# Zero matmuls in the start-up chain, the first weight tile in halves, four copies moved to GpSimd and a shallower weight prefetch in an eight-core recommendation kernel

## The chip, the cores and the metric

One Trainium2 chip, all eight of its cores. The batch of 2048 rows is split over the cores, 256 rows each; every core reads all weights. The metric is the device time in microseconds of the slowest core.

## The reference

For each batch row there are 40 fields of 8 numbers (320 columns). They go through a batch normalisation, `x = (emb - mean) * rsqrt(var + eps) * weight + bias`, which gives `V0`. A squeeze-and-excite step takes the mean of each field's 8 numbers, passes it through two small matrices with ReLU (40 to 5 to 40) and multiplies each field by its gate, which gives `Vse`. For both `Vse` and `V0`, every field is multiplied by one 8x8 matrix, and the product of each pair of fields (780 pairs, 8 numbers each) is formed: `t[:, i] * V[:, j]`. Laid side by side that is a feature row of 12,480 numbers. A network follows:

```python
h = relu(h @ d_w1.T + d_b1)      # 12480 -> 1024
h = relu(h @ d_w2.T + d_b2)      # 1024 -> 512
out = sigmoid(h @ d_w3.T + d_b3) # 512 -> 1
```

All data is fp32. The first layer holds nearly all of the work: 12,480 x 1024 weights, 51 MB.

## The kernel before

Features lie on the partitions, the batch on the free axis. The 12,480 features are cut into 98 tiles (`TILES`, `NT` = 98) of 128 rows each (one has 64). Phase 0 holds the products of `V0`, phase 1 those of the gated `Vse`. A tile is either a "cross" of two groups of 8 fields, in one of 8 rotations of the left group, or a "within" tile of pairs inside groups. The left operand of a rotated cross tile is a copy of `t_tab` (the projected fields), shifted by c times 8 partitions by DMA into the ring `left`; the operands of a within tile are copied into the ring `within`.

For each tile n, the following happens:

- GpSimd's queue loads 128x1024 weights (512 KB) into `wraw`, a ring of 6 (line 392). It waits on `w_lo`, so that it runs `ahead` tiles before VectorE: `min(6, 3 + n // 4)`. Tile 0 is loaded by SP (line 337).
- ScalarE rounds the weights to fp32r, `whi` (`round_w`, line 404), and the feature tile to `phi` (`round_feature`, line 412). `whi`, `wlo`, `praw`, `phi` and `plo` are rings of 4, freed by `tile_done` of TensorE.
- VectorE forms the product `praw` (line 509, or 504 for one form), and the low parts `wlo = wraw - whi` (`split_w`, line 513) and `plo = praw - phi` (`split_feature`, line 521).
- TensorE runs, for each of the two batch tiles `bt` of 128 rows and each half h of 512 columns, three matmuls into the same PSUM bank: phi x whi (line 693), phi x wlo (696), plo x whi (699). That is twelve matmuls of 512 columns a tile. Tile 0 has its own function, `layer1_first` (line 661), with all hi x hi products first, then plo x whi, then phi x wlo.

The order of the work is written out by hand for each engine, with semaphores between them. VectorE's loop is `split_w(n)`, `split_feature(n)`, `product(n + 1)`; ScalarE's is `round_w(n)`, `round_feature(n)`.

The start-up chain is the part around the change. SP loads `head` (normalisation constants, the 8x8 matrix, masks; line 336), weight tile 0 (337), then x of blocks 2 to 4 (338); ScalarE's queue loads x of blocks 0 and 1 (427). VectorE makes var + eps (559) and the block-diagonal matrix `diag` (560); ScalarE takes the root (431); four small VectorE steps give the scale (564 to 571, signalled by `bn_step` and `scaled`). VectorE centres (`centre`, 552) and normalises (`normalize`, 556) blocks 0 and 1. TensorE has in the meantime run eight matmuls on a zeroed tile (line 743) and waits for `diag_ready`; then `project` (738) multiplies block 0 and block 1 with `diag`. VectorE multiplies the result out of PSUM with x for tile 0 (582 and 509), then makes `plo` (521), centres block 2, and makes `wlo` of tile 0 (513). ScalarE copies the projections to `t_tab` (`copy_t`, 416, signalled by `t_ready`). After tile 0 TensorE projects block 2 and runs the squeeze (644), then tile 1. The excite step (651) follows tile 8.

SP's queue goes on with `load_left(0, 1)` (line 310): for this first rotation, `SPLIT_ROTATION`, the copies come straight from `t_tab`, eight of them in two pieces per run, because `t_twice` (line 290, a doubled copy for later rotations) is not there yet. Then it loads `t_twice`, the first within tile and so on. The relevant lines of VectorE's and ScalarE's start are:

```python
            split_feature(0)
            dve.wait_ge(x_in[1], 16)
            centre(2)
            split_w(0)
            centre(4)
            product(1)
            centre(3)
```

The last three tiles are run for batch tile 0 first, then batch tile 1; the second and third layers follow at the end.

Of the kernel before, what the change touches and what calls it, by code (L numbers as in the profile page):

```python
# [20 lines left out]
BANK = 512  # L21
HALVES = HID1 // BANK
# [79 lines left out]
def build():  # L102
# [100 lines left out]
    x_in = [sem(f"x_in{part}") for part in range(2)]  # L203
# [11 lines left out]
    w_first = sem("w_first")  # L215
# [20 lines left out]
    def left_dmas(ph, c):  # L236
        return 8 if (ph, c) == SPLIT_ROTATION else 4
# [37 lines left out]

    with ctx, nc.Block() as block:

        @block.sync
        def _(sp):
# [7 lines left out]
            def load_twice(ph):  # L287
                for copy in range(2):
                    for odd in range(2):
                        sp.dma_start(t_twice[copy * HALF:(copy + 1) * HALF, ph, :, odd, :],  # L290
                                     t_tab[odd * HALF:(odd + 1) * HALF, ph, 0:2, :]).then_inc(twice_in[ph], 16)

            def load_left(ph, c):
                slot, signal = left_slot(ph, c), left_in[left_slot(ph, c)]
                at = shifted.index((ph, c))
                if at >= LEFT_RING:

                    sp.wait_ge(products, crosses[shifted[at - LEFT_RING]][-1] + 1)
                for h, g, j, n in sorted(LEFT_RUNS, key=lambda run: run[1] < 2):

                    if (ph, c) == SPLIT_ROTATION:
                        sp.wait_ge(t_ready, T_ORDER.index(g // 2) + 1)
                        runs = [(0, group_rows(t_tab, ph, g, c * EMB, HALF - c * EMB)),
                                (HALF - c * EMB, group_rows(t_tab, ph, g, 0, c * EMB))]
# [32 lines left out]
            sp.dma_start(wraw[:, 0, :], w1[0]).then_inc(w_first, 16)  # L337
            sp.dma_start(v_tab[:, 0, 2:, :], x_rows[:, 2:, :]).then_inc(x_in[1], 16)

# [41 lines left out]
        @block.gpsimd  # L381
        def _(pool):
            nc.gpsimd.memset(ones[:].bitcast(f32), 1.0).then_inc(b2_cleared, 1)
            nc.gpsimd.memset(b2_parts[:].bitcast(f32), 0.0).then_inc(b2_cleared, 1)
            for n in range(1, NT):

                ahead = min(W_RAW, 3 + n // 4)
                if 1 <= n <= 2:
                    pool.wait_ge(x_in[n - 1], 16)
                if n >= ahead:  # L390
                    pool.wait_ge(w_lo, n - ahead + 1)
                pool.dma_start(wraw[:, n % W_RAW, :], w1[n]).then_inc(w_in[n % W_RAW], 16)  # L392

        @block.scalar
        def _(act):
            def round_w(n):
                if n == 0:
                    act.wait_ge(w_first, 16)
                else:
                    act.wait_ge(w_in[n % W_RAW], 16 * (n // W_RAW + (n % W_RAW > 0)))  # L400
# [31 lines left out]
            round_w(0)  # L432
# [5 lines left out]
            round_w(1)  # L438
            normalize(4)
            round_feature(1)  # L440
# [37 lines left out]
        def _(dve):  # L478
            def product(n):
                tile, rows = TILES[n], rows_of(n)  # L480
                if tile[0] == "cross":
                    _, ph, c, j, blk = tile
                    if n == 0:
                        dve.wait_ge(t_psum, 1)
                    elif c == 0:
                        if ph == 0:
                            dve.wait_ge(t_ready, 2)
                    else:
                        dve.wait_ge(left_in[left_slot(ph, c)], left_count(ph, c))
                    if ph == 0:  # L490
# [19 lines left out]

            def split_w(n):
                dve.wait_ge(w_hi, n + 1)
# [75 lines left out]
            split_w(0)  # L588
            centre(4)
            product(1)  # L590
# [49 lines left out]
        def _(pe):  # L640
# [13 lines left out]
            def layer1_first():  # L654
# [3 lines left out]
                def products(p_part, w_part, start):  # L658
                    for bt in range(BTILES):
                        for h in range(HALVES):  # L660
# [4 lines left out]
                products(phi, whi, True)  # L665
                pe.wait_ge(p_lo, 1)
                products(plo, whi, False)
                pe.wait_ge(w_lo, 1)
                return products(phi, wlo, False)

            def layer1(n, bt):
# [22 lines left out]
                pe.wait_ge(w_lo, n + 1)  # L694
# [7 lines left out]
            def tile_ready(n):  # L702
                pe.wait_ge(w_hi, n + 1)
                pe.wait_ge(p_hi, n + 1)
                if rows_of(n) == HALF or n == NT - 1:
                    pe.wait_ge(w_lo, n + 1)
# [35 lines left out]
            for _ in range(WARM_UP):  # L742
                nc.tensor.matmul(bank[:, SQUEEZE, :], idle[:, 0:P], idle[:], start=True, stop=True)  # L743
            pe.wait_ge(diag_ready, 1)
            project(0)
            project(1)
            for n in range(NT - SPLIT):
# [112 lines left out]
```

## Time and profile before

| What | Value |
|---|---|
| Time, three timed runs | 298.54, 319.44 and 341.07 us; median 319.44 us |
| Time of the profiled execution | 298.29 us |
| Its span on the slowest core, first to last instruction | 296.7 us |
| Spans of the eight cores | 295.2 to 296.7 us |
| TensorE busy on the slowest core | 289.7 us, 98% |
| VectorE, ScalarE, GpSimd busy | 207.7, 148.9, 52.0 us |
| HBM read | 55.34 MB, 187 GB/s over the span |

The profile is of one execution. PE is TensorE's matmuls, PEld its weight loads, DVE VectorE, ACT ScalarE, POOL GpSimd and SP SyncE; a q behind a name is that engine's queue of DMA issues. A line L392 is line 392 of the code. Times are microseconds from the start of the span, durations of single instructions are in ns in grouped rows. Matmuls overlap one another, so the distance of their starts says more than the duration of one. What stands in square brackets is the idle time of the engine just before, and what ended it.

### The profile page before, as it was taken

Reading aid. Unit: us, or ns where it says so; the run is one execution under the profiler, and the core shown is the slowest. Engines: PE = TensorE matmul, PEld = TensorE weight load, DVE = VectorE, ACT = ScalarE, POOL = GpSimd, SP = SyncE. Lnnn points to the kernel's source line nnn. Section 1 sums busy time; section 2 is a strip of 40 time slices with the busy share of each in tenths; the row PEclk is TensorE's granted clock in tenths of the full one; section 3 lists DMA queues with packets and bytes.
Section 4 is the critical chain, followed back from the end, with each engine's and each line's share of the span. In section 5 each row is a group of like instructions: output and inputs, shape, how many; then the busy total and the mean of one; then the engine's idle time right before and its main releaser. Section 6 shows DMA issues by size and latency. Waiting matters only on the chain.

```text
span 296.7 us, 5167 instructions; the slowest of 8 cores (295.2 to 296.7 us)
## 1 busy us (share of the span) xinstructions
PE 289.7 (98%) x1288; PEld 236.7 (80%) x1288; DVE 207.7 (70%) x351; ACT 148.9 (50%) x225; POOL 52.0 (18%) x103
## 2 busy tenths in 40 slices
PE   4899999999999999999999999999999999999996
PEld 1668888888888888888888888888888888888885
DVE  3867879776677667667767677667699967775342
ACT  2567637545544554454455544554776565443110
POOL 1222312212211221122122221221122112100000
PEclk9999999999999999999999999999999999999999
DMA  7599999999999999987968994866956555600000
GB/s 170 173 277 322 303 304 275 313 320 269 317 299 338 292 283 291 286 280 208 291 222 256 306 317 157 296 219 191 268 199 204 178 195 205 205 10 0 0 2 1
DMA packets 30546, 67.09 MB, mean 226 GB/s; under 512 B 4911, under 2 KB 16310, under 8 KB 30518
## 3 DMA queue, kind: packets, MB, share of 16 engines
q0 software_dynamic: 13968, 50.86, 54.2%
q1 hardware_dynamic: 16406, 15.64, 20.0%
q8 instruction: 12, 0.20, 0.3%
q10 hardware_dynamic: 144, 0.26, 0.3%
q14 instruction: 16, 0.13, 0.2%
HBM read 55.34 MB, written 0.00 MB: 187 GB/s over the span
## 4 chain that ended last, share of the span: by engine, by line
PE 96%; DMA 1%; DVE 1%; issue 0%; ACT 0%; DVEq 0%; ACTq 0%
PE bank L693 29%; PE bank L696 29%; PE bank L699 29%; PE bank L661 2%; DMA head<-head_rows 1%; PE bank L727 1%; PE bank L729 1%; PE bank L728 1%; PE bank L738 1%; PE bank L718 1%; PE bank L644 0%; PE bank L688 0%; PE bank L687 0%; PE bank L689 0%; PE bank L681 0%
## 5 line engine op out<-in xcount | busy, mean ns | idle before, releaser
L513 DVE TENSOR_TENSOR wlo<-wraw,whi 128x1024 fp32r<-128x1024 f32 x98 | 120.0, 1225 | 63.8 <-ACT whi L404 63.6
L404 ACT ACTIVATE whi<-wraw 128x1024 fp32r<-128x1024 f32 x98 | 103.9, 1060 | 105.5 <-PE bank L699 101.3
L699 PE MATMUL bank<-whi,plo 128*128 128x512 f32 x380 | 117.1, 389 | 0.0
L693 PE MATMUL bank<-whi,phi 128*128 128x512 f32 x380 | 117.0, 389 | 0.0
L696 PE MATMUL bank<-wlo,phi 128*128 128x512 f32 x380 | 117.0, 389 | 0.0
L392 POOL DMA_DIRECT2D wraw<-w x97 | 51.3, 529 | 204.0 <-DVE wlo L513 196.5
L693 PEld LDWEIGHTS bank<-whi,phi 128*128 128x128 f32 x380 | 71.2, 188 | 15.1 <-issue 0.4
L699 PEld LDWEIGHTS bank<-whi,plo 128*128 128x128 f32 x380 | 71.3, 188 | 14.9
L696 PEld LDWEIGHTS bank<-wlo,phi 128*128 128x128 f32 x380 | 71.3, 188 | 14.8
L412 ACT ACTIVATE phi<-praw 128x256 fp32r<-128x256 f32 x97 | 39.0, 402 | 10.6 <-DVE praw L509 9.2
L521 DVE TENSOR_TENSOR plo<-praw,phi 128x256 fp32r<-128x256 f32 x97 | 40.7, 419 | 0.2 <-DVE praw L509 0.2
L509 DVE TENSOR_TENSOR praw<-left,v_tab 128x256 f32<-128x256 f32 x70 | 29.3, 419 | 0.1
L472 ACT ACTIVATE h1hi<-bank 128x512 fp32r<-128x512 f32 x4 | 2.2, 596 | 12.6 <-PE bank L718 12.6
L727 PE MATMUL bank<-w2hi,h1hi 128*128 128x256 f32 (+1 forms) x24 | 7.8, 325 | 0.0
L728 PE MATMUL bank<-w2lo,h1hi 128*128 128x256 f32 (+1 forms) x24 | 7.7, 319 | 0.0
L729 PE MATMUL bank<-w2hi,h1lo 128*128 128x256 f32 (+1 forms) x24 | 7.6, 318 | 0.0
L509 DVE TENSOR_TENSOR praw<-within 128x256 f32<-128x256 f32 (+1 forms) x18 | 7.5, 419 | 0.0
L622 DVE SCALAR_TENSOR_TENSOR h1lo<-bank,h1hi 128x512 fp32r<-128x512 f32 x4 | 2.6, 687 | 5.7 <-ACT h1hi L472 5.7
L606 DVE TENSOR_TENSOR w2lo<-w2raw,w2hi 128x512 fp32r<-128x512 f32 x8 | 5.5, 685 | 0.0
L743 PE MATMUL bank<-idle 128*128 128x512 bf16 x8 | 3.6, 628 | 1.9 <-DVE idle L545 1.9
L738 PE MATMUL bank<-v_tab,diag 128*128 128x256 f32 x6 | 2.6, 571 | 2.8 <-DVE v_tab L556 2.8
L619 DVE TENSOR_TENSOR h<-bank,b1s 128x512 f32<-128x512 f32 x4 | 2.6, 686 | 3.4 <-PE bank L689 3.4
(78 smaller groups left out, 78.0 us busy)
## 6 DMA issues: line engine op xcount, KB each, us to landing
wraw<-w POOLq DMA_DIRECT2D x97, 512.0 KB, 7.0
left<-t_twice SPq DMA_DIRECT2D x26, 128.0 KB, 6.3
w2raw<-w SPq DMA_DIRECT2D x8, 256.0 KB, 11.4
left<-t_twice SPq DMA_DIRECT2D x26, 64.0 KB, 6.5
t_twice<-t_tab SPq DMA_DIRECT2D x8, 128.0 KB, 7.4
within<-t_tab SPq DMA_DIRECT2D x10, 56.0 KB
within<-v_tab SPq DMA_DIRECT2D x10, 56.0 KB
wraw<-w SPq DMA_DIRECT2D x1, 512.0 KB, 5.7
```

The source lines that it names most:

```text
L392: pool.dma_start(wraw[:, n % W_RAW, :], w1[n]).then_inc(w_in[n % W_RAW], 16)
L404: nc.scalar.activation(whi[:, n % W_RING, :], wraw[:, n % W_RAW, :], ACT.Copy).then_inc(w_hi, 1)
L412: nc.scalar.activation(phi[0:rows, n % P_RING, :], praw[0:rows, n % P_RING, :], ACT.Copy).then_inc(p_hi, 1)
L509: nc.vector.tensor_tensor(praw[0:rows, n % P_RING, :], a, b, ALU.mult).then_inc(products, 1)
L513: nc.vector.tensor_tensor(wlo[:, n % W_RING, :], wraw[:, n % W_RAW, :], whi[:, n % W_RING, :].bitcast(f32), ALU.subtract).then_inc(w_lo, 1)
L521: nc.vector.tensor_tensor(dst, praw[0:rows, slot, :], phi[0:rows, slot, :].bitcast(f32), ALU.subtract).then_inc(p_lo, 1)
L693: nc.tensor.matmul(h1_bank(bt, h), whole, w[0][h], start=False, stop=False)
L696: nc.tensor.matmul(h1_bank(bt, h), whole, w[1][h], start=False, stop=False)
L699: last = nc.tensor.matmul(h1_bank(bt, h), lo, w[0][h], start=False, stop=False)
L727: nc.tensor.matmul(dst, hi, w2hi[:, k, cols], start=k == 0 and not last_columns(bt, part), stop=False)
L728: nc.tensor.matmul(dst, hi, w2lo[:, k, cols], start=False, stop=False)
L729: last = nc.tensor.matmul(dst, lo, w2hi[:, k, cols], start=False, stop=k == KT2 - 1)
```

## The change

- Zero matmuls: the warm-up becomes a helper, `keep_busy`. Behind the warm-up, TensorE waits for `bn_root`, then for the three steps of `bn_step`, `scaled` and the first `centred`, and runs one zero matmul after each: 512 columns, or 256 for the three steps. Two more of 256 columns stand behind the two projections.
- The first weight tile is loaded, rounded and split in two halves of 512 columns, with semaphores of their own (`w_first[h]`, `w_half`, `w_half_lo`). `layer1_first` goes over the halves in its outer loop and waits for each half. `w_hi` and `w_lo` now count from tile 1 on, so all waits on them are one lower.
- Input x: SP loads block 2 alone, then waits for the second half of weight tile 0, then loads blocks 3 and 4 (`x_in[2]`).
- Left copies: of the eight copies of the first rotation, SP issues the four that read the first projected block pair; GpSimd issues the other four behind `t_ready` 2, signalled by `left_split`, ahead of weight tile 4.
- Prefetch: `ahead` becomes `min(6, 4 + n // 12)`. Weight tile 2 waits for the second half of tile 0 to land, weight tile 3 for blocks 3 and 4 of x. GpSimd's two memsets move behind weight tile 12.
- Order: VectorE makes `product(1)` before it centres blocks 4 and 3; ScalarE rounds feature tile 1 before it normalises block 4.

```diff
+    def split_runs(ph, c, g):
+        return [(0, group_rows(t_tab, ph, g, c * EMB, HALF - c * EMB)), (HALF - c * EMB, group_rows(t_tab, ph, g, 0, c * EMB))]
 # SP
             def load_twice(ph):
+                if ph == 0:
+                    sp.wait_ge(t_ready, 2)
...
                     if (ph, c) == SPLIT_ROTATION:
-                        sp.wait_ge(t_ready, T_ORDER.index(g // 2) + 1)
+                        if g // 2 != T_ORDER[0]:
+                            continue
+                        sp.wait_ge(t_ready, 1)
+                        runs = split_runs(ph, c, g)
...
-            sp.dma_start(wraw[:, 0, :], w1[0]).then_inc(w_first, 16)
-            sp.dma_start(v_tab[:, 0, 2:, :], x_rows[:, 2:, :]).then_inc(x_in[1], 16)
+            for h in range(HALVES):
+                cols = slice(h * BANK, (h + 1) * BANK)
+                sp.dma_start(wraw[:, 0, cols], w1[0][:, cols]).then_inc(w_first[h], 16)
+            sp.dma_start(v_tab[:, 0, 2, :], x_rows[:, 2, :]).then_inc(x_in[1], 16)
+            sp.wait_ge(w_first[HALVES - 1], 16)
+            sp.dma_start(v_tab[:, 0, NATURAL:, :], x_rows[:, NATURAL:, :]).then_inc(x_in[2], 16)
 # GpSimd
-            nc.gpsimd.memset(ones[:].bitcast(f32), 1.0).then_inc(b2_cleared, 1)
-            nc.gpsimd.memset(b2_parts[:].bitcast(f32), 0.0).then_inc(b2_cleared, 1)
+            def load_split_left():
+                ph, c = SPLIT_ROTATION
+                pool.wait_ge(t_ready, 2)
+                for h, g, j, n in LEFT_RUNS:
+                    if g // 2 == T_ORDER[1]:
+                        for r0, src in split_runs(ph, c, g):
+                            rows = src.shape[0]
+                            dst = left[h * HALF + r0:h * HALF + r0 + rows, left_slot(ph, c), j:j + n, :]
+                            pool.dma_start(dst, src.unsqueeze(1).to_broadcast([rows, n, NB])).then_inc(left_split, 16)
             for n in range(1, NT):
-                ahead = min(W_RAW, 3 + n // 4)
-                if 1 <= n <= 2:
-                    pool.wait_ge(x_in[n - 1], 16)
-                if n >= ahead:
-                    pool.wait_ge(w_lo, n - ahead + 1)
+                ahead = min(W_RAW, 4 + n // 12)
+                if n == 1:
+                    pool.wait_ge(x_in[0], 16)
+                if n == 2:
+                    pool.wait_ge(w_first[HALVES - 1], 16)
+                if n == 3:
+                    pool.wait_ge(x_in[2], 16)
+                if n == ahead:
+                    load_split_left()
+                    pool.wait_ge(w_half_lo, HALVES)
+                if n > ahead:
+                    pool.wait_ge(w_lo, n - ahead)
                 pool.dma_start(wraw[:, n % W_RAW, :], w1[n]).then_inc(w_in[n % W_RAW], 16)
+                if n == 2 * W_RAW:
+                    nc.gpsimd.memset(ones[:].bitcast(f32), 1.0).then_inc(b2_cleared, 1)
+                    nc.gpsimd.memset(b2_parts[:].bitcast(f32), 0.0).then_inc(b2_cleared, 1)
 # ScalarE
-            round_w(0)
+            for h in range(HALVES):
+                cols = slice(h * BANK, (h + 1) * BANK)
+                act.wait_ge(w_first[h], 16)
+                nc.scalar.activation(whi[:, 0, cols], wraw[:, 0, cols], ACT.Copy).then_inc(w_half, 1)
...
+            round_feature(1)
             normalize(4)
-            round_feature(1)
 # VectorE
+            def split_first():
+                for h in range(HALVES):
+                    cols = slice(h * BANK, (h + 1) * BANK)
+                    dve.wait_ge(w_half, h + 1)
+                    last = nc.vector.tensor_tensor(wlo[:, 0, cols], wraw[:, 0, cols], whi[:, 0, cols].bitcast(f32), ALU.subtract)
+                    last.then_inc(w_half_lo, 1)
...
             centre(2)
-            split_w(0)
+            split_first()
+            product(1)
+            dve.wait_ge(x_in[2], 16)
             centre(4)
-            product(1)
             centre(3)
 # TensorE
-                def products(p_part, w_part, start):
-                    for bt in range(BTILES):
-                        for h in range(HALVES):
+                def products(p_part, w_part, start, ready=None):
+                    for h in range(HALVES):
+                        if ready:
+                            pe.wait_ge(ready, h + 1)
+                        for bt in range(BTILES):
...
-            for _ in range(WARM_UP):
-                nc.tensor.matmul(bank[:, SQUEEZE, :], idle[:, 0:P], idle[:], start=True, stop=True)
-            pe.wait_ge(diag_ready, 1)
+            def keep_busy(times, cols=BANK):
+                for _ in range(times):
+                    nc.tensor.matmul(bank[:, SQUEEZE, 0:cols], idle[:, 0:P], idle[:, 0:cols], start=True, stop=True)
+            keep_busy(WARM_UP)
+            pe.wait_ge(bn_root, 1)
+            keep_busy(1)
+            for step in (2, 3, 4):
+                pe.wait_ge(bn_step, step)
+                keep_busy(1, HALF_BANK)
+            pe.wait_ge(scaled, 1)
+            keep_busy(1)
+            pe.wait_ge(centred, 1)
+            keep_busy(1)
             project(0)
             project(1)
+            keep_busy(2, HALF_BANK)
```

## Rows read from the trace of the kernel before

**Rows 1.** The page of the slowest core: busy times.
```profile
PE 289.7 (98%) x1288; PEld 236.7 (80%) x1288; DVE 207.7 (70%) x351; ACT 148.9 (50%) x225; POOL 52.0 (18%) x103
```

**Rows 2.** Cores: us from first to last instruction, mean granted clock.
```profile
core 3: 296.0 us, clock 1.000
...
core 5: 296.7 us, clock 1.000
```

**Rows 3.** The chain that ended last, core 5: start us, us, what.
```profile
30.77 0.45 PE bank L693 x2
...
32.13 0.45 PE bank L693 x2
```

**Rows 4.** Timeline of PE, core 5: start us, us, engine, line, count.
```profile
1.87 3.57 PE L743 MATMUL bank<-idle 128*128 128x512 bf16 x8 [1.87 <-DVE idle L545]
8.21 2.05 PE L738 MATMUL bank<-v_tab,diag 128*128 128x256 f32 x4 [2.77 <-DVE v_tab L556]
10.08 2.04 PE L661 MATMUL bank<-whi,phi 128*128 128x512 f32 x4
...
13.63 1.41 PE L661 MATMUL bank<-wlo,phi 128*128 128x512 f32 x4
14.87 0.59 PE L738 MATMUL bank<-v_tab,diag 128*128 128x256 f32 x2
...
16.88 0.73 PE L693 MATMUL bank<-whi,phi 128*128 128x512 f32 x2
```

**Rows 5.** Windows, core 0: engines' busy us, granted clock, DMA share, GB/s.
```profile
7.00:8.00 1.00, 0.26 (x1) 0.29 (x2) 0.80 (x3) 0.68 (x1) 0.00 (x0) 1.00 0.86 244
...
10.00:11.00 1.00, 1.00 (x4) 0.81 (x3) 1.00 (x2) 0.82 (x3) 0.43 (x1) 0.50 0.05 21
```

**Rows 6.** Timeline of PE, core 3: first projection, first tile, a later stall.
```profile
7.11 0.67 PE L738 MATMUL bank<-v_tab,diag 128*128 128x256 f32 x2 [1.67 <-DVE v_tab L556]
...
11.44 1.17 PE L661 MATMUL bank<-wlo,phi 128*128 128x512 f32 x4 [0.62 <-DVE wlo L513]
...
14.45 0.72 PE L693 MATMUL bank<-whi,phi 128*128 128x512 f32 x2
...
28.93 0.70 PE L693 MATMUL bank<-whi,phi 128*128 128x512 f32 x2 [0.36 <-ACT phi L412]
```

**Rows 7.** Timeline of DVE, core 7: the head has landed.
```profile
5.78 0.17 DVE L559 TENSOR_SCALAR bn_work<-head 128x5 f32<-128x5 f32 x1 [3.34 <-DMA head<-head_rows]
```

**Rows 8.** Timeline of all engines, core 5, 5 to 20 us.
```profile
5.60 0.17 DVE L559 TENSOR_SCALAR bn_work<-head 128x5 f32<-128x5 f32 x1 [3.16 <-DMA head<-head_rows]
...
9.74 0.53 POOL L392 DMA_DIRECT2D wraw<-w  x1 [3.15 <-DMA v_tab<-x_rows]
...
10.82 6.76 SPq L310 DMA_DIRECT2D left<-t_tab  x8
11.10 1.22 DVE L513 TENSOR_TENSOR wlo<-wraw,whi 128x1024 fp32r<-128x1024 f32 x1
...
12.11 1.04 ACT L404 ACTIVATE whi<-wraw 128x1024 fp32r<-128x1024 f32 x1
...
12.87 1.07 POOL L392 DMA_DIRECT2D wraw<-w  x2 [2.60 <-DVE wlo L513]
...
17.62 2.82 SPq L290 DMA_DIRECT2D t_twice<-t_tab  x4
```

**Rows 9.** Page, part 5: pieces of 512 columns on ACT and DVE.
```profile
L472 ACT ACTIVATE h1hi<-bank 128x512 fp32r<-128x512 f32 x4 | 2.2, 596 | 12.6 <-PE bank L718 12.6
...
L606 DVE TENSOR_TENSOR w2lo<-w2raw,w2hi 128x512 fp32r<-128x512 f32 x8 | 5.5, 685 | 0.0
```

**Rows 10.** Issues by line of core 5, the two input loads.
```profile
v_tab<-x_rows SPq DMA_DIRECT2D x1, 384.0 KB, 7.2
...
v_tab<-x_rows ACTq DMA_DIRECT2D x1, 256.0 KB, 4.2
```

**Rows 11.** The weight ring's tile, core 5, first 95 us.
```profile
DMA to landing us min/median/max: 3.4/8.3/9.8
```

More of the change, by code:

```diff
@@ L21 @@
 BANK = 512
+HALF_BANK = BANK // 2
 HALVES = HID1 // BANK
@@ L202, in build @@
     head_in, se_in, ident_in, tail_in, w2_in = (sem(n) for n in ("head_in", "se_in", "ident_in", "tail_in", "w2_in"))
-    x_in = [sem(f"x_in{part}") for part in range(2)]
+    x_in = [sem(f"x_in{part}") for part in range(3)]
+    left_split = sem("left_split")
     warm_set, idle_set = sem("warm_set"), sem("idle_set")
@@ L214, in build @@
     w_in = [sem(f"w_in{s}") for s in range(W_RAW)]
-    w_first = sem("w_first")
+    w_first = [sem(f"w_first{h}") for h in range(HALVES)]
+    w_half, w_half_lo = sem("w_half"), sem("w_half_lo")
     products, p_hi, p_lo = sem("products"), sem("p_hi"), sem("p_lo")
@@ L236, in left_dmas @@
     def left_dmas(ph, c):
-        return 8 if (ph, c) == SPLIT_ROTATION else 4
+        return 4
     def within_dmas(tile):
@@ L301, in load_left @@
                     if (ph, c) == SPLIT_ROTATION:
-                        sp.wait_ge(t_ready, T_ORDER.index(g // 2) + 1)
-                        runs = [(0, group_rows(t_tab, ph, g, c * EMB, HALF - c * EMB)),
-                                (HALF - c * EMB, group_rows(t_tab, ph, g, 0, c * EMB))]
+                        if g // 2 != T_ORDER[0]:
+                            continue
+                        sp.wait_ge(t_ready, 1)
+                        runs = split_runs(ph, c, g)
                     else:
@@ L396, in round_w @@
             def round_w(n):
[L397 to L400, printed above, removed]
+                act.wait_ge(w_in[n % W_RAW], 16 * (n // W_RAW + (n % W_RAW > 0)))
                 if n >= W_RING:
@@ L489, in product @@
                         dve.wait_ge(left_in[left_slot(ph, c)], left_count(ph, c))
+                        if (ph, c) == SPLIT_ROTATION:
+                            dve.wait_ge(left_split, 64)
                     if ph == 0:
@@ L509, in product @@
                 nc.vector.tensor_tensor(praw[0:rows, n % P_RING, :], a, b, ALU.mult).then_inc(products, 1)
+            def split_first():
[4 more added lines that the diff above has]
+                    last.then_inc(w_half_lo, 1)
             def split_w(n):
-                dve.wait_ge(w_hi, n + 1)
+                dve.wait_ge(w_hi, n)
                 nc.vector.tensor_tensor(wlo[:, n % W_RING, :], wraw[:, n % W_RAW, :], whi[:, n % W_RING, :].bitcast(f32),
@@ L663, in products @@
                     return last
-                products(phi, whi, True)
+                products(phi, whi, True, w_half)
                 pe.wait_ge(p_lo, 1)
                 products(plo, whi, False)
-                pe.wait_ge(w_lo, 1)
-                return products(phi, wlo, False)
+                return products(phi, wlo, False, w_half_lo)
             def layer1(n, bt):
@@ L693, in layer1 @@
                     nc.tensor.matmul(h1_bank(bt, h), whole, w[0][h], start=False, stop=False)
-                pe.wait_ge(w_lo, n + 1)
+                pe.wait_ge(w_lo, n)
                 for h in range(HALVES):
@@ L702, in tile_ready @@
             def tile_ready(n):
-                pe.wait_ge(w_hi, n + 1)
                 pe.wait_ge(p_hi, n + 1)
+                if n:
+                    pe.wait_ge(w_hi, n)
                 if rows_of(n) == HALF or n == NT - 1:
-                    pe.wait_ge(w_lo, n + 1)
+                    pe.wait_ge(w_lo, n)
                     pe.wait_ge(p_lo, n + 1)
```

## The prediction

> **What bounds the kernel now.** I read the busy times first: PE is busy 289.7 us of a span of 296.7, 98% [rows 1], so nothing but PE's start, its clock and its tail can move the end. The chain of waits is then read for the pace: two pieces of line 693 follow one another at 30.77 and 32.13, so one half of the batch (six matmuls of 512 columns) takes 1.36 us, a matmul 0.227 us and a whole feature tile 2.72 us [rows 3]. That pace is that of the 2.4 GHz level: 512 columns in 0.227 us. The timeline of PE shows when this pace starts: tile 1 at 16.88 us on core 5 [rows 4]. From there to the end of the span are 296.7 - 16.88 = 279.8 us. All that the change touches lies before that point, or in the supply of weights shortly after it.
>
> Before 16.88 core 5 does: eight zero matmuls (1.87, 3.57 us in all), 2.77 us of idling, four halves of projections at 8.21, and from 10.08 the twelve matmuls of tile 0. The first eight of these twelve take 13.63 - 10.08 = 3.55 us, 0.44 us each, the last four 14.87 - 13.63 = 1.24, or 0.31 each [rows 4]. 0.44 us for 512 columns is the 1.2 GHz level. The record of core 5 has the clock at 1.00 nevertheless; on core 0 the windows do show it: granted clock 1.00 at 7 to 8 us, after PE sat idle, and 0.50 at 10 to 11 us, with PE busy throughout [rows 5]. Core 3 is the counter-example: its head row landed early, PE was idle only 1.67 us, its projections took 0.67 us a pair, and it stood at tile 1 at 14.45 [rows 6].
>
> Yet core 3, 2.43 us ahead of core 5 at tile 1, ends only 0.7 us ahead (296.0 against 296.7) [rows 2]: 296.0 - 14.45 = 281.55, which is 1.7 us more than core 5 needs. The timeline shows such a loss at 28.93: PE waits for a feature tile whose rounding on ScalarE is queued behind the rounding of a late weight tile [rows 6]. So a PE that starts earlier can run into the weights. That is the second limit.
>
> **The change part by part, on the path.** The chain's head: L559 runs when the head has landed; on core 5 it is at 5.60 and the projection at 8.21, 2.61 us later [rows 8, 4]. The latest of these rows is core 7's at 5.78 [rows 7], so its projection comes at 8.39. Nothing in the change shortens these BN steps.
>
> *Zero matmuls.* Added are three of 512 and five of 256 columns. Each depends on the step that PE would have waited for anyway. At 0.44 us for a cold 512 the one behind `centred` ends about 0.1 us before the projection is ready (first centre at about 7.13 + 0.41, projection at 8.21); the two of 256 behind the projections lie beside VectorE's product of tile 0. Cost on the path: 0 to 0.4 us (both of the latter cold), I take 0.1. Gain: with the clock at the upper level for all twelve, eight times 0.44 - 0.227 = 1.7, and four times 0.31 - 0.227 = 0.33, about 2.0 us. The bounds are 0 (it stays at 1.2 GHz) and 2.0.
>
> *First weight tile in halves, low half by columns.* ScalarE's rounding of the first tile is done at about 8.4, ahead of the need at 10; halves of 0.60 us [rows 9] change nothing there, bar cores where the weights land late. The low part is one VectorE instruction of 1.22 us from 11.10 to 12.32 on core 5 [rows 8]. A warm PE would want it 8 x 0.227 = 1.8 us after its first matmul. Core 3 shows that: 0.62 us of waiting [rows 6]. In halves of 0.69 us [rows 9], with the matmuls now ordered by columns, PE can start after the first; the whole 0.62 us is covered, to within 0.1.
>
> Together, from core 3, whose clock stayed up: projection at 7.11 to tile 1 at 14.45 is 7.34 us, less 0.62 is 6.72 us. Core 7: 8.39 + 6.72 + 0.1 = 15.2. Core 5: 8.21 + 6.72 = 14.9 instead of 16.88, 1.95 us less, which agrees with the 2.0 above.
>
> *The input split, and the waits it adds.* Blocks 3 and 4 of x (256 KB) are now issued behind a wait of SP for the second half of the weights, at about 7.2 instead of 2.4. VectorE waits for them before two centrings and the low part of weight tile 1, and GpSimd before weight tile 3. The same size landed in 4.2 us on ScalarE's queue, the old load of 384 KB in 7.2 us [rows 10]. With 4.2 they land at about 11.9, when VectorE is still at the low part of tile 0: no cost. With 7.2 they land at 14.9; two centrings (0.33 us each in sequence) and 1.22 us follow, the low part is there at 16.8, and PE wants it at 14.9 + 0.45 = 15.4: 1.4 us. I take 0, as the row of the same size says; both ends are kept. Behind SP's wait are se2, the left copies and t_twice, none needed before 11.
>
> *Four copies by GpSimd.* SP took 6.76 us for the eight, waits included, and only then issued t_twice at 17.62 [rows 8]; now t_twice comes some 3 us earlier, which no one waits for yet. GpSimd pays: it waits for the second t copy (about 11.9), issues four copies and then weight tile 4. No such copy stands on GpSimd's queue; its weight issues take 0.53 us [rows 8], SP's copies 6.76 / 8 = 0.85, so 2.1 to 3.4 us. Weight tile 4 is issued at 14.6 to 15.8 instead of 13.4 [rows 8]. Landing takes 3.4 to 9.8 us, median 8.3 while up to six tiles are under way [rows 11]; with two ahead of it I take 6. It lands at 20.6 to 21.8, is rounded (1.04 us) by 21.7 to 22.9, and PE wants it at 14.9 + 3 x 2.72 = 23.1. Cost 0 with 0.2 to 1.4 us to spare; with 8.3 us of landing and the later issue, 24.1 + 1.1 - 23.1 = 2.1 us. Tile 2 gains instead: issued at about 7.3, not 9.74 [rows 8].
>
> *Fetched less far ahead.* With four tiles ahead the loop is landing + 1.04 + 1.22 us against 4 x 2.72 = 10.9, so landing may take 8.6 us. Up to tile 11 that holds; from 12 there are five (11.3 us allowed), from 24 six. Fewer tiles under way should shorten landing. Before tile 8 the old rule was also four or three. The losses of core 3 [rows 6] can come back: 0 to 1.7 us; I take 0.1 for a core that starts at 15.2. GpSimd's two memsets move behind issue 12; GpSimd idles most of the span [rows 1], cost nothing.
>
> The DMA page of the Trainium skill ("DMA: Bandwidth & Descriptors", section "Issuing engines are not separate DMA queues") says that moving issues to another engine saves only issuing time, since all run on the same engines. By it the four copies gain nothing for the weights' bytes; my sum has no such gain either, and the rule takes away the hope of one.
>
> The page "SBUF — State Buffer", section "SBUF: two separate sides", speaks against the move: GpSimd can't write descriptors while VectorE runs certain two-port operations. In the rows, GpSimd's issues of 12.87 stand at 0.53 us each beside a VectorE that is busy [rows 8]. By the rule each of the four copies could wait out a 0.41 us centring, 0.8 us for the two centrings left then, and weight tile 4 would still be in time by my lower bound.
>
> **Sum.** Tile 1 at 15.2 on the latest core, + 279.8 = 295.0; + 0.3 for a core whose clock still falls for part of the stretch (bounds 0 to 1.7); + 0.1 of supply (0 to 2.1) = 295.4 us span. The profiled execution took 298.29 us with a span of 296.7, 1.6 us around it: 297.0 us. The three timed runs lie between 298.54 and 341.07 with a median of 319.44; the profiled execution agrees with the lowest, and I forecast against these two: 1.3 us or 0.4% less.
>
> **Rivals.**
> 1. The clock does not hold. Before the projection stand 3 x 0.23 + 3 x 0.11 = 1.0 us of zero matmuls in a gap of 2.8 us (2.0 at the lower level), which may be too thin. For it: on core 5 it was low after 3.57 us of warm-up. Against it: PE then had 2.77 us without any work [rows 4]. Then only the halves count, and a cold PE wants the low part late anyway: 298.3, no change.
> 2. The gain is given back to the weights. For it: core 3, of 2.43 us ahead, kept 0.7 [rows 2, 6]. Against it: weight tile 2 is issued 2.4 us earlier. Given back 1.3 us: 298.3.
> 3. Slower. Place: GpSimd's queue between tiles 4 and 11. If landing stays at the 9.8 us of the longest row, the loop takes 9.8 + 2.3 = 12.1 instead of 10.9 us for four tiles, 0.3 us a tile, 2.4 us for eight, and weight tile 4 adds 2.1 us less the 1 us to spare: 297.0 + 3.5 = 300.5. It decides from landings above 8.6 us. Against it: landings were that long with more tiles under way.
> 4. A larger gain: the smaller first loads let the head and x land earlier, by 1.5 us (core 3's L559 was 1.1 us earlier than core 5's, since its projection was [rows 6, 4]), and all clocks hold: 295.0.
>
> **Chances.** Forecast 0.52, rival 1 0.15, rival 2 0.16, rival 3 0.10, rival 4 0.07. The likeliest case alone spans 295.9 to 298.0. The range reaches rivals 1 and 2, all of rival 4 but its lower side, and all of rival 3 but its upper: 295.0 to 300.2, with some 0.04 left out below and 0.08 above, and the rest of 0.2 for what I do not see. 2% is 6 us, about what a measurement of this kernel can tell from no change. None of the cases comes near it: it would take over twice the whole gain to be had before tile 1, or landings of 10 us far beyond tile 11. Faster by over 2%: 0.03; within 2%: 0.93; slower: 0.04.
>
> **What would show it.** In the changed profile: the twelve matmuls of tile 0 at 0.23 us each on every core, granted clock 1.00 from 6 to 16 us; no wait for `wlo` in tile 0; tile 1 at 15.2 or before on the latest core; weight tile 4 issued before 15.8 and landed before 22; landings below 8.6 us for tiles 4 to 11; no PE idle between tile 1 and tile 20; end of span less start of tile 1 at 279.8. The forecast is wrong if tile 1 stays beyond 16, or if that last difference grows beyond 281.

## The result and the profile after

The changed kernel is slower: the ratio of its time to that of before is 1.0088, 95% interval 1.0054 to 1.0123. In the three runs that this compares it took 300.12 to 303.15 us; the profiled execution took 302.38 us with a span of 300.8 us. 298.29 x 1.0088 is 300.9 us, where 297.0 had been forecast, with a range up to 300.2. The medians over all timed runs, 311.55 and 309.7 us, hold disturbed runs of both kernels and are left aside.

The change moved the time the other way than forecast. The page and the table of cores (span and granted clock):

```profile
span 300.8 us, 5203 instructions; the slowest of 8 cores (295.9 to 300.8 us)
...
PE 292.1 (97%) x1296; PEld 236.4 (79%) x1296; DVE 208.2 (69%) x352; ACT 149.8 (50%) x226; POOL 54.4 (18%) x107
```

```profile
core 1: 295.9 us, clock 1.000
...
core 5: 298.7 us, clock 0.994
core 6: 300.8 us, clock 0.994
core 7: 296.7 us, clock 1.000
```

All cores of before ended between 295.2 and 296.7 us; now they lie between 295.9 and 300.8. TensorE is still 97% busy, so the page alone does not show the loss. The timeline of PE does. Core 5, the slowest of before [rows 4]:

```profile
7.16 1.44 PE L781 MATMUL bank<-v_tab,diag 128*128 128x256 f32 x4
...
8.79 1.17 PE L704 MATMUL bank<-whi,phi 128*128 128x512 f32 x4
...
10.72 1.13 PE L704 MATMUL bank<-wlo,phi 128*128 128x512 f32 x4
11.69 0.59 PE L781 MATMUL bank<-v_tab,diag 128*128 128x256 f32 x2
...
13.69 0.73 PE L735 MATMUL bank<-whi,phi 128*128 128x512 f32 x2
16.48 0.70 PE L738 MATMUL bank<-wlo,phi 128*128 128x512 f32 x2 [2.05 <-DVE wlo L553]
```

In this code line 781 is the projection (738 before), 704 tile 0 (661), 735, 738 and 741 the three matmuls of a tile (693, 696, 699). The twelve matmuls of tile 0 start between 8.79 and 11.69: 0.24 us each, where they took 0.44 and 0.31. Tile 1 starts at 13.69, not at 16.88, 3.2 us earlier. Over the eight cores it starts at 13.5 to 15.5 us (14.5 to 16.9 before). The first part of the plan worked. But the last line shows PE waiting 2.05 us for the low part of weight tile 1 (`wlo`, made by VectorE), in the middle of tile 1. Core 6 waits longer, and later again:

```profile
13.95 0.74 PE L735 MATMUL bank<-whi,phi 128*128 128x512 f32 x2
16.03 0.70 PE L738 MATMUL bank<-wlo,phi 128*128 128x512 f32 x2 [1.34 <-DVE wlo L553]
...
27.12 0.70 PE L735 MATMUL bank<-whi,phi 128*128 128x512 f32 x2 [2.56 <-ACT phi L440]
28.03 1.13 PE L738 MATMUL bank<-wlo,phi 128*128 128x512 f32 x2 [0.21 <-DVE wlo L553]
28.96 1.05 PE L741 MATMUL bank<-whi,plo 128*128 128x512 f32 x2
...
31.52 0.63 PE L741 MATMUL bank<-whi,plo 128*128 128x512 f32 x2
```

Two long waits of 1.34 and 2.56 us are named. What follows the second is not named as a wait: from 28.03 to 31.52 stand eight matmuls, 0.44 us each. The windows of core 6 show why (columns as in [rows 5]):

```profile
23.00:24.00 1.00, 1.00 (x6) 0.80 (x5) 0.00 (x0) 0.00 (x0) 0.00 (x0) 1.00 1.12 317
24.00:27.00 3.00, 0.56 (x3) 0.14 (x1) 0.34 (x1) 1.36 (x2) 0.00 (x0) 1.00 0.94 320
...
29.00:30.00 1.00, 1.00 (x4) 0.81 (x3) 1.00 (x2) 0.94 (x3) 0.00 (x0) 0.50 0.60 141
...
32.00:33.00 1.00, 1.00 (x6) 0.82 (x5) 0.70 (x1) 1.00 (x3) 0.00 (x0) 1.00 0.71 190
```

PE was busy for 0.56 of 3 us from 24 to 27, and the granted clock is 0.50, the 1.2 GHz level, from 29 to 30 and 1.00 again from 32. The eight matmuls cost 3.49 - 8 x 0.227 = 1.7 us more than at the 2.4 GHz level. Core 5 has the same after its 2.05 us. So the wait of 2.56 us, with the lower clock behind it, costs 4.3.

A measure for all cores is the way from the start of tile 1 to the excite step behind tile 8. Undisturbed it takes 21.9 us; what exceeds 22.0 us counts as lost:

| Kernel | start of tile 1, cores | excite step, cores | lost between, cores |
|---|---|---|---|
| before | 14.5 to 16.9 | 37.2 to 38.8 | 1.5 on core 3, 0.4 or less on the others |
| after | 13.5 to 15.5 | 37.9 to 42.9 | 0.5 to 7.0, all eight |

From the excite step to the end of the span core 5 of before takes 296.7 - 38.8 = 257.9 us, core 6 of after 300.8 - 42.9 = 257.9. The other cores of both profiles take 257.9 to 258.2. Nothing is gained or lost after tile 8; the prefetch depth that differs from tile 8 on is thereby nearly out of the question already.

The chain of waits of core 6 names the cause (start us, us, what):

```profile
2.01 5.00 DMA wraw<-w
7.08 6.83 DMA v_tab<-x_rows
13.96 0.49 issue
14.46 0.52 POOL wraw L420
15.02 1.57 POOL left L405 x3
17.40 7.97 DMA wraw<-w
25.50 1.06 ACT whi L432
26.66 1.24 DVE wlo L553
28.03 1.13 PE bank L738 x2
```

It is to be read from the top: the second half of weight tile 0 lands at 7.0; only then does SP issue blocks 3 and 4 of x, which take 6.83 us; only then does GpSimd issue weight tile 3 (14.46) and, behind it, the four left copies (15.02); only then weight tile 4, at 17.40, which takes 8 us to land. On ScalarE it is rounded at 25.50, and PE, done with tile 3 at about 24.5, stands. PE's row names `phi`, the feature tile, because ScalarE rounds that one only behind the weights (26.47, below). Before, core 5 issued weight tile 4 at 13.4 [rows 8]; on the eight cores it went from 11.7 to 13.4 us to 14.6 to 17.8. The same landing of x also holds VectorE:

```profile
9.57 3.44 SPq L320 DMA_DIRECT2D left<-t_tab  x4
...
14.01 0.73 DVE L592 TENSOR_SCALAR v_tab<-v_tab,head 128x256 f32<-128x256 f32 x2 [2.33 <-DMA v_tab<-x_rows]
...
14.67 1.22 DVE L553 TENSOR_TENSOR wlo<-wraw,whi 128x1024 fp32r<-128x1024 f32 x1
...
17.40 1.13 POOL L420 DMA_DIRECT2D wraw<-w  x2
...
25.50 1.06 ACT L432 ACTIVATE whi<-wraw 128x1024 fp32r<-128x1024 f32 x1 [4.65 <-DMA wraw<-w]
26.47 0.40 ACT L440 ACTIVATE phi<-praw 128x256 fp32r<-128x256 f32 x1
```

The two centrings (592) start at 14.01 and the low part of weight tile 1 (553) at 14.67, when PE has wanted it since 14.4.

Not every core has a late x. On core 7 it lands at 11.1 us, and weight tile 4 is issued at 14.60; it lands 7.8 us later, and PE waits all the same:

```profile
14.60 1.14 POOL L420 DMA_DIRECT2D wraw<-w  x2
...
24.13 0.70 PE L735 MATMUL bank<-whi,phi 128*128 128x512 f32 x2 [1.17 <-ACT phi L440]
```

### The profile page after: what moved, and what is told of

It is laid out like the page before. It is cut to its first block, busy times and chain, and to the rows that moved or that the text cites. A ratio compares the mean times of both kernels' runs of the same rounds, so it can differ in the third digit from the quotient of the medians.

```text
span 300.8 us, 5203 instructions; the slowest of 8 cores (295.9 to 300.8 us)
## 1 busy us (share of the span) xinstructions
PE 292.1 (97%) x1296; PEld 236.4 (79%) x1296; DVE 208.2 (69%) x352; ACT 149.8 (50%) x226; POOL 54.4 (18%) x107
## 4 chain that ended last, share of the span: by engine, by line
PE 90%; DMA 7%; POOL 1%; issue 1%; DVE 1%; ACT 0%; SPq 0%; DVEq 0%; ACTq 0%; POOLq 0%
PE bank L738 28%; PE bank L741 28%; PE bank L735 28%; DMA wraw<-w 4%; DMA v_tab<-x_rows 2%; PE bank L770 1%; PE bank L772 1%; PE bank L771 1%; POOL left L405 1%; PE bank L761 1%; DVE wlo L553 0%; ACT whi L432 0%; PE bank L729 0%; PE bank L730 0%; PE bank L731 0%
## 5 line engine op out<-in xcount | busy, mean ns | idle before, releaser
L553 DVE TENSOR_TENSOR wlo<-wraw,whi 128x1024 fp32r<-128x1024 f32 x97 | 118.8, 1225 | 67.8 <-ACT whi L432 67.8
L432 ACT ACTIVATE whi<-wraw 128x1024 fp32r<-128x1024 f32 x97 | 102.8, 1060 | 114.9 <-PE bank L741 94.8
L741 PEld LDWEIGHTS bank<-whi,plo 128*128 128x128 f32 x380 | 71.8, 189 | 15.2
L788 PE MATMUL bank<-idle 128*128 128x512 bf16 (+1 forms) x16 | 6.1, 536 | 1.9 <-DVE idle L585 1.9
L788 PEld LDWEIGHTS bank<-idle 128*128 128x128 bf16 x16 | 1.8, 120 | 5.5 <-issue 5.4
## 6 DMA issues: line engine op xcount, KB each, us to landing
w2raw<-w SPq DMA_DIRECT2D x8, 256.0 KB, 11.4
```

The source lines that it names most:

```text
L553: nc.vector.tensor_tensor(wlo[:, n % W_RING, :], wraw[:, n % W_RAW, :], whi[:, n % W_RING, :].bitcast(f32), ALU.subtract).then_inc(w_lo, 1)
L741: last = nc.tensor.matmul(h1_bank(bt, h), lo, w[0][h], start=False, stop=False)
```

## The experiments

Theory A: weight tile 4 is issued too late, because the wait for x and four copies stand ahead of it on GpSimd's queue, and x itself is issued late. Rival B: the DMA engines are full in any order, so who starts earlier waits longer. Others stand with the runs. "Core median" is the median of all cores' spans over the runs compared, a steadier number than the slowest core; it is 297.2 us for the changed kernel (three runs). The experiments ran in three groups, each beside runs of before: 295.95 us for before in the first (no zero matmuls, copies on SP, x not held back, zero matmuls alone), 296.05 in the second (copies behind tile 5, later wait for x, old prefetch, copies on SP with x not held back) and 295.9 in the last (the other three). All ratios are to before. The ranges of waits are those of the profiled execution.

### Without the zero matmuls

```diff
-            pe.wait_ge(bn_root, 1)
-            keep_busy(1)
...
-            pe.wait_ge(centred, 1)
-            keep_busy(1)
+            pe.wait_ge(diag_ready, 1)
             project(0)
             project(1)
-            keep_busy(2, HALF_BANK)
```

> The changed kernel without its zero matmuls. Theory A (the late issue of weight tile 4, behind the wait for blocks 3 and 4 of x and four copies on GpSimd, sets when PE may go on): tile 1 starts 1 to 2.5 us later on most cores, but the excite step comes at 39 to 43 us as in the changed kernel, and the time stays within 0.5 us of it, some 300.5. Rival B (the DMA engines are full in any order, so whoever starts earlier only waits longer): the same here. Rival C (the zero matmuls themselves cost something, power or clock): the time falls back to 298.3.

Ratio 1.0039 (1.0021 to 1.0058), core median 297.0. PE on core 4:

```profile
8.48 2.05 PE L781 MATMUL bank<-v_tab,diag 128*128 128x256 f32 x4 [3.04 <-DVE v_tab L596]
10.46 2.05 PE L704 MATMUL bank<-whi,phi 128*128 128x512 f32 x4
...
13.94 1.10 PE L704 MATMUL bank<-wlo,phi 128*128 128x512 f32 x4
...
16.88 0.73 PE L735 MATMUL bank<-whi,phi 128*128 128x512 f32 x2
```

The first eight matmuls of tile 0 are at 0.44 us each again (10.46 to 13.94), and tile 1 is back at 16.88; over the cores it starts at 14.7 to 16.9. The losses up to the excite step shrink to 0 to 3.1 us, the excite step comes at 37.8 to 40.5 us. The core median did not move (297.2 to 297.0): for the typical core the weights, not PE's start, set the end. The ratio is 0.0049 lower, some 1.5 us, where theory A had expected at most 0.5 us and an excite step at 39 us or later: that part of the expectation missed, though the intervals of the two ratios overlap narrowly (1.0058 and 1.0054). A likely reason, argued and not shown, is that the longest waits fall on cores that start early, of which there are fewer here. Theory A and rival B both allow for waits that depend on the start; rival C (back to before) falls, as 1.0 lies outside the interval.

### All eight copies on SP

```diff
-        return 4
+        return 8 if (ph, c) == SPLIT_ROTATION else 4
...
-                        if g // 2 != T_ORDER[0]:
-                            continue
-                        sp.wait_ge(t_ready, 1)
+                        sp.wait_ge(t_ready, T_ORDER.index(g // 2) + 1)
...
-                    load_split_left()
...
-                            dve.wait_ge(left_split, 64)
```

> The changed kernel with all eight left copies on SP again. Theory A: weight tile 4 is issued 2.4 us earlier on each core (13.0 to 15.4 instead of 15.4 to 17.8), the wait of PE before tile 4 (0.4 to 2.6 us) goes on nearly all cores, the time falls by 1.5 to 2 us to about 299. Rival B: weight tile 4 lands no earlier than before, the excite step stays at 39 to 43 us and the time at 300.5.

Ratio 0.9984 (0.9959 to 1.0008), core median 295.45. With this one part undone the ratio is 1.0% below that of the changed kernel, and the core median 0.6%. GpSimd and PE on core 6, which again has a late x:

```profile
7.54 0.57 POOL L417 DMA_DIRECT2D wraw<-w  x1 [1.85 <-DMA wraw<-w]
14.64 1.05 POOL L417 DMA_DIRECT2D wraw<-w  x2 [6.53 <-DMA v_tab<-x_rows]
16.61 0.53 POOL L417 DMA_DIRECT2D wraw<-w  x1 [0.93 <-DVE wlo L548]
```

```profile
16.20 1.13 PE L733 MATMUL bank<-wlo,phi 128*128 128x512 f32 x2 [1.74 <-DVE wlo L548]
```

Weight tiles 3 and 4 go out together at 14.64 and 15.2, 2.2 us earlier for tile 4. PE's wait at tile 4 is gone, and no other core waits more than 0.3 us there; what stays is the wait in tile 1 (1.74 us), as VectorE still waits for x, and a granted clock of 0.50 behind it, from 17 to 19 us. Cores 0, 3 and 6 still lose 1.8 to 3.5 us up to the excite step. Rival B falls: the same bytes in the same first 30 us, and the weights are in time.

### x not held back

```diff
-            sp.wait_ge(w_first[HALVES - 1], 16)
             sp.dma_start(v_tab[:, 0, NATURAL:, :], x_rows[:, NATURAL:, :]).then_inc(x_in[2], 16)
```

> The changed kernel with SP's load of blocks 3 and 4 of x issued at once, without its wait for the first weight tile. Theory A: it lands at 9 to 10.5 us instead of 11.3 to 14.9, PE's wait for the low part in tile 1 (0.8 to 2.1 us on cores 0, 5, 6) goes, weight tile 4 is issued 0 to 2.4 us earlier, held then by the t copies at about 11.5 and by the four copies; the time falls by 1 to 1.5 us to about 299.3; the first weight tile lands up to 1 us later. Rival B: no change.

Ratio 1.0009 (0.9981 to 1.0037), core median 295.85. GpSimd issues weight tile 3 at 9.0 to 10.8 us instead of 11.3 to 14.9; no core waits in tile 1. Weight tile 4 leaves at 13.7 to 15.8 and two cores still wait for it by more than 0.3 us (1.89 and 0.71). With the copies still on GpSimd every core loses 0.6 to 4.3 us up to the excite step. The expectation held in its places; the ratio fell by 0.8%, some 2.4 us, more than the 1 to 1.5 us expected, but the interval includes the expected 299.3 us.

### The zero matmuls alone, on the kernel before

The edit is the helper `keep_busy` with its waits, nothing else.

> The kernel before with the zero matmuls alone. Theory A: all twelve matmuls of tile 0 run at 0.23 us, tile 1 starts 1 to 2 us earlier on the cores that were cold; weight tile 4 is still issued at 11.6 to 13.4, so little is lost after it: 0.5 to 1.3 us faster than before, about 297.3. Rival B: all of it is lost in waits between tiles 1 and 8, 298.3.

Ratio 0.998 (0.9961 to 1.000), core median 295.3, 0.65 us below before. Six of eight cores lose nothing up to the excite step, core 1 0.6 and core 7 2.5 us. So a gain shows in the core median and is mostly kept with the old order of loads; in the ratio, whose interval ends at 1.000, it is only just clear of nothing. Core 5 started tile 1 at 15.63, core 4 at 14.07.

### The copies on GpSimd, but behind weight tile 5

```diff
                 if n == ahead:
-                    load_split_left()
                     pool.wait_ge(w_half_lo, HALVES)
+                if n == 6:
+                    load_split_left()
```

> The changed kernel with GpSimd's four left copies issued behind weight tile 5 instead of ahead of weight tile 4. Theory A (their place on the queue, 2.4 us of issuing between weight tiles 3 and 4, is what costs): weight tile 4 is issued 2.4 us earlier, the ratio to before falls from 1.009 to about 0.999, as with the copies on SP (0.998). Rival D (copies on GpSimd's queue cost by their descriptors or data sharing the weights' ring, wherever they stand): the ratio stays above 1.004.

Ratio 1.0032 (1.0007 to 1.0057), core median 296.6, between the 0.999 of theory A and the 1.004 above which rival D had it. Weight tile 4 is issued at 11.6 to 14.6 and its wait is gone; but the copies now land so late that VectorE waits for them before the product of tile 5. VectorE on core 2:

```profile
25.97 0.42 DVE L543 TENSOR_TENSOR praw<-left,v_tab 128x256 f32<-128x256 f32 x1 [1.79 <-DMA left<-t_tab]
```

These waits, 1.75 to 3.08 us on the eight cores, delay all behind them, and each core loses 0.7 to 2.3 us by the excite step. So there was no free place for 2.4 us of issuing on this queue: ahead of tile 4 it delays the weights, behind tile 5 the products. Theory A in its simple form, that only the place ahead of tile 4 costs, was too optimistic. Rival D, a cost of such copies wherever they stand, is not excluded by the ratio, whose interval reaches 1.0057; the trace names the wait for the copies' landing.

### VectorE's wait for x moved behind the low parts of tile 1

```diff
             product(1)
-            dve.wait_ge(x_in[2], 16)
-            centre(4)
-            centre(3)
...
                 split_feature(n)
+                if n == 1:
+                    dve.wait_ge(x_in[2], 16)
+                    centre(4)
+                    centre(3)
```

> The changed kernel with VectorE's wait for blocks 3 and 4 of x, and the two centrings behind it, moved behind the low parts of tile 1. Theory A: PE's wait in tile 1 (0.8 to 2.1 us on three cores) goes, but weight tile 4 is issued as late as before; PE then waits longer for it at tile 4, so the excite step moves by 0.5 us at most, and the ratio stays at 1.006 to 1.009. Rival E (VectorE's wait is itself the main loss): the ratio falls to about 1.001.

Ratio 1.0049 (1.0031 to 1.0067), core median 296.9. No wait in tile 1, but PE on core 2 waits at tile 4 instead, two other cores at tiles 2 and 3:

```profile
25.15 0.70 PE L736 MATMUL bank<-whi,phi 128*128 128x512 f32 x2 [2.06 <-ACT phi L440]
```

The main loss is not VectorE's wait: rival E's 1.001 lies outside the interval. The ratio came out a little below the 1.006 to 1.009 that theory A had expected, with the interval reaching into it.

### The old depth of prefetch

```diff
-                ahead = min(W_RAW, 4 + n // 12)
+                ahead = min(W_RAW, max(4, 3 + n // 4))
```

> The changed kernel with the old depth of prefetch from tile 8 on, min(6, max(4, 3 + n // 4)). Theory A: nothing changes (1.006 to 1.009), since PE's waits all lie before tile 7 and the span from the excite step to the end is 257.9 us in both profiles. Rival F (fewer tiles ahead starve PE later on): falls by 0.003 or more.

Ratio 1.0064 (1.0041 to 1.0086), core median 297.3. Its interval overlaps that of the changed kernel, and the core medians agree within 0.1 us; the losses up to the excite step are 0 to 4.4 us. The shallower prefetch costs nothing that these runs can tell.

### Copies on SP and x not held back

Both edits from above together.

> The changed kernel with the copies on SP and the load of blocks 3 and 4 of x not held back. Theory A: the two causes add up, PE has no wait between tiles 1 and 8 beyond 0.5 us on any core, tile 1 starts at 13.5 to 15.7, and the time is 1 to 1.5 us below before: ratio 0.995 to 0.997. Rival B (a PE that starts earlier meets full DMA engines): waits of 1 us and more come back on the early cores, the ratio stays at 0.998 or above.

Ratio 0.9953 (0.9934 to 0.9972), core median 294.3: faster than both kernels, in four runs compared, 297.22 to 297.72 us. GpSimd on core 5:

```profile
9.77 0.59 POOL L416 DMA_DIRECT2D wraw<-w  x1 [2.48 <-DMA v_tab<-x_rows]
11.99 0.62 POOL L416 DMA_DIRECT2D wraw<-w  x1 [1.64 <-DVE wlo L542]
14.19 0.53 POOL L416 DMA_DIRECT2D wraw<-w  x1 [1.57 <-DVE wlo L547]
```

Weight tile 3 goes at 9.77, tile 4 at 11.99 behind the low part of tile 0. No core has any wait of PE between tile 1 (13.7 to 16.0 us) and the excite step (35.6 to 37.9). Rival B is refuted once more, and theory A in its full form (x and the copies) stands: the loss is all on these two edits. In the core median they are worth 2.9 us together, against 1.75 for the copies and 1.35 for x when undone alone.

### That version without zero matmuls

> The version with the copies on SP and x not held back, without the zero matmuls. Theory A (with weights in time, a warm TensorE is worth its 1 to 2 us in full): some cores run tile 0 at 0.43 us a matmul and start tile 1 at 16 to 17 us; the time goes from 0.995 back to 0.998 to 1.000 of before. Rival B: the start of PE doesn't matter, the ratio stays at 0.995.

Ratio 0.9983 (0.9967 to 1.000), core median 295.65. Tile 1 at 15.3 to 17.0 us, nothing lost behind it. With the weights in time the zero matmuls are worth 1.35 us in the core median (1.5 when each version is set against before in its own group) and 0.3% in the time; the intervals of the two ratios overlap narrowly (0.9972 and 0.9967).

### That version with tile 0 rounded and split whole

```diff
-                nc.scalar.activation(whi[:, 0, cols], wraw[:, 0, cols], ACT.Copy).then_inc(w_half, 1)
+            nc.scalar.activation(whi[:, 0, :], wraw[:, 0, :], ACT.Copy).then_inc(w_half, 2)
...
+                nc.vector.tensor_tensor(wlo[:, 0, :], wraw[:, 0, :], whi[:, 0, :].bitcast(f32), ALU.subtract).then_inc(w_half_lo, 2)
```

> The version with the copies on SP and x not held back, with the first weight tile loaded in halves but rounded and split by one instruction each again. PE should wait 0.3 to 0.6 us for the low part in tile 0, tile 1 start that much later, the ratio rise by 0.001 to 0.002 to 0.997. If the halves are worth nothing it stays at 0.995.

Ratio 0.9948 (0.9928 to 0.9967), core median 294.7. PE on core 1:

```profile
8.84 1.18 PE L697 MATMUL bank<-whi,phi 128*128 128x512 f32 x4
...
11.12 1.17 PE L697 MATMUL bank<-wlo,phi 128*128 128x512 f32 x4 [0.18 <-DVE wlo L542]
12.12 0.59 PE L774 MATMUL bank<-v_tab,diag 128*128 128x256 f32 x2
```

The same core in the version with halves:

```profile
9.08 1.16 PE L698 MATMUL bank<-whi,phi 128*128 128x512 f32 x4
...
11.97 0.59 PE L775 MATMUL bank<-v_tab,diag 128*128 128x256 f32 x2
```

The profile names a wait of 0.18 us for the low part, 0.18 to 0.21 on the six cores that wait for it. The distance of the starts says more: tile 0 takes 12.12 - 8.84 = 3.28 us here and 11.97 - 9.08 = 2.89 in halves, so the whole tile costs 0.39 us on these cores. That lies within the 0.3 to 0.6 expected. The rise of the ratio by 0.001 to 0.002 was not seen; a difference to the version in halves can't be told in the ratio.

### That version with weight tile 3 not waiting for x

```diff
-                if n == 3:
-                    pool.wait_ge(x_in[2], 16)
```

> The version with the copies on SP and x not held back, and weight tile 3 issued without its wait for blocks 3 and 4 of x, at about 8.5 us instead of 9.2 to 11.7. If weights are still scarce there the ratio falls to 0.993; as PE has no wait left between tiles 1 and 8 I expect 0.995, unless weight tile 3 delays the load of x and with it VectorE.

Ratio 0.9948 (0.9917 to 0.9979), core median 294.75. Weight tile 3 is issued at 6.7 to 8.5 us; no change can be told, and PE had no wait left there to take away. The best three versions, 0.9948 to 0.9953, can't be told apart.

## Why the prediction was wrong

The forecast was 297.0 us, within 295.0 to 300.2, and faster than before; measured are 300.9 and slower. The steps in the prediction's order:

**The clock.** This step held in the main. Tile 0 was priced at 2.0 us for core 5; it starts tile 1 3.2 us earlier, of which about 1 us is that its projection came earlier (7.16, not 8.21), which differs from run to run. Not every core ran all of the chain at the upper level: the four halves of projections took 1.90 us on core 1 and 2.05 on core 4, as in the cold row of before, and core 4's first four matmuls 0.31 us each. Latest tile 1: 15.5 us, forecast 15.2. The price with the weights in time, 1.35 us in the core median, is two thirds of the 2.0, which was that of core 5. One support of the step was thin: core 3 was taken to have kept its clock because PE was idle for only 1.67 us, but core 6 of before was idle for 1.45 us and its granted clock was 0.50 from 10 to 12 us.

**The halves.** Priced at 0.62 us from core 3's named wait; the halves alone are worth 0.39 by the starts of the matmuls. On core 3 tile 0 took 12.45 - 8.74 = 3.71 us, 0.8 more than the 2.9 of the changed kernel, and 0.42 of that was its VectorE's wait for block 2 of x ahead of the low part, a block that the change lets land alone. So the price was near, but a wait was put down to its last cause alone.

**The input split.** This is the first failed step. I gave both ends, 4.2 and 7.2 us, and took the 4.2 of a load of the same size, which was issued at the very start beside the head and weight tile 0. Issued at 7.08, with weight tile 1 under way and weight tile 2 issued at 7.57, it took 6.8 us on core 6 and 7.2 on core 5. On the other six cores it took 3.3 to 5.3 us, so 4.2 was a fair value for a core, but the metric is the slowest of eight, and the chance that one of eight meets the upper end was not in the sum. (The landings at 11.9 and 14.9 were also written 0.5 us later than their terms add up to: 7.2 + 4.2 is 11.4, and 7.2 + 7.2 is 14.4.) The price of the upper end, 1.4 us in tile 1, was 1.34 on core 6 and 2.05 on core 5. The first agreement is in part luck: x landed at 13.9 there and not at 14.9, but PE wanted the low part at 14.4 and not at 15.4.

**The copies on GpSimd.** This is the step that failed worst. Undone, it takes 1.0% off the ratio, against 0.8% for the input split; which of the two cost more the intervals do not tell. The text said that GpSimd waits "for the second t copy (about 11.9), issues four copies and then weight tile 4". It left out what it had said a paragraph before, that weight tile 3 waits for x on the same queue. Its 14.6 to 15.8 for weight tile 4 are 11.9 plus one weight issue of 0.53 us and the copies, so they hold only if x has landed by 11.9; from its own upper end of 14.9 the same sum gives 17.5 to 18.8. With x at 13.9 the copies start at 15.0, and weight tile 4 leaves at 17.4. The two prices were bounded one by one, each from both sides, but they stand in a series on one queue, and the high end of the first was never carried into the second. The four issues took 2.38 us, inside the 2.1 to 3.4 that were given; the landing took 8.0 us against the 6 that were taken, and 5.3 to 8.4 on the other cores. That term alone uses up the 0.2 to 1.4 us to spare: on core 7, whose x was in time and whose weight tile 4 left at 14.60, PE waited 1.17 us. The sum also had no term for weight tile 3, which now waits for x: on core 0 it is issued at 13.45, and PE waits 1.19 us for what is made of it, at 21.46.

The Trainium skill's section "Issuing engines are not separate DMA queues" (page "DMA: Bandwidth & Descriptors"), by which issuing from another engine saves only the time of issuing, had been used to expect no gain. There was none. The runs show where that time goes: it is spent on the other engine, 2.38 us here, and as the weights' loads stand behind it, putting the copies back is worth 3.1 us (the ratios 1.0088 and 0.9984). The wait for descriptors that the prediction took from the Trainium skill's page "SBUF — State Buffer", section "SBUF: two separate sides", did not show: the four copies took 2.38 us on core 1, beside two centrings of VectorE, and 2.38 us on core 6, where none ran beside them.

**Fetched less far ahead.** Held: 0, as far as these runs can tell.

**What the sum had no term for.** The clock fell behind a long wait of PE, which cost 1.7 us on core 6. Of its 7.0 us lost, 4.3 are named waits (1.34, 0.22, 2.56 and 0.21) and 1.7 the clock. Of the other 1.0, about 0.8 stands at the same four waits, where the starts lie further apart than the named waits say.

**The rivals.** Rival 3 had the right place (GpSimd's queue at tile 4) and the right sign, at 300.5 us against 300.9, but the wrong mechanism: it put the loss on landings above 8.6 us up to tile 11; in truth weight tile 4 was issued late, and every later one behind it. Rival 2 said that a PE that starts earlier meets the weights. With the order of loads mended that is not so.

## What to carry to other kernels

When a wait is added on a queue, write down the whole series of issues behind it and run the sum with the pessimistic end of each landing to the last of them, not step by step. Where the slowest of eight cores counts, take a load's time from the slow end of its spread, not from a row of the same size. And a gain at the start of the bounding engine is only worth what its supply allows: mend the supply first (here the two edits undone), then the zero matmuls pay.

## What was not expected of the hardware

The clock was lost in the middle of a kernel that is 97% busy: granted clock 0.50 on core 6 at 29 to 31 us, after PE had been idle for 2.56 us, and on core 5 at 18 to 21 after 2.05 us, while core 0, with waits of 1.19 and 0.72 us, and core 2, with 1.96 us, kept it at 1.00. With the copies on SP it fell on core 6 after 1.74 us. The length of a wait alone does not tell. The mean clock of the whole span shows that only as 0.994 against 1.000.

A load of 256 KB took 4.2 us at the very start, and one of the same size, issued at 6.1 to 8.6 us, from 3.3 to 7.2 us over the eight cores of one execution.
